# Routed factors of a mixture of experts: spread over partitions by transfers from DRAM, one row to 32 partitions, in place of three bf16 parts and a selection product on TensorE

## The chip, the core and the metric

One Trainium2 chip, of which the program uses one core. The metric is device microseconds of one execution of the whole program, from 4096 tokens in DRAM to 4096 tokens in DRAM. The kernel before takes 2495.28 us (median of 3 runs, 2491.68 to 2496.5).

## The reference, cut to what matters

```python
x = x + attention(layernorm(x), ...)                 # (8, 512, 128), 16 heads; untouched by the change
x = x + ffn(layernorm(x), ...)

def ffn(x, Wr, br, Wup, bup, Wgate, bgate, Wdown, bdown):    # 64 experts, hidden size 32 each
    router_scores = softmax(xt @ Wr + br)                    # 4096 tokens x 64 experts
    fs = grouped_routing_scores(router_scores)               # the routed factors: most are zero
    up   = einsum('td,edh->teh', xt, Wup) + bup
    gate = einsum('td,edh->teh', xt, Wgate) + bgate
    h = silu(up) * gate * fs[:, :, None]                     # one factor for the 32 hidden columns of an expert
    return einsum('teh,ehd->td', h, Wdown) + fs @ bdown      # fs is divided by its sum over the experts
```

All experts are computed for all tokens; the routing enters as the factor `fs`. The kernel leaves `fs` undivided until the end and divides the result by the sum of factors of each token.

## The kernel before, in words

Three stages follow one another. **Attention** (to about 1917 us) fills most of the time. **Selection** (to about 2100 us) sorts and counts the router scores on VectorE and ends with `routed` (128 x 2048, kept in the tensor k3T): partition `half * 64 + e` holds the factors of expert `e` for the 2048 tokens of one half. It comes in two pieces: columns 0 to 511 first (flag `routed_ready` 1), the other 1536 later (`routed_ready` 2).

The **expert stage** is the one that changes. It goes over 8 blocks of 512 tokens (4 rounds `jj`, 2 halves each), and in each block over 16 tiles `m`. A tile is 4 experts x 32 hidden columns = 128 partitions, by 512 tokens: 128 tiles in all, numbered `n` = 0 to 31 in a round. For each tile:

- TensorE, `up` (lines 1217 to 1233): product with Wup into PSUM bank `s` (L1225), with Wgate into bank `2 + s` (L1227), and the **selection product** into bank `4 + s` (L1231). The last multiplies a 96 x 128 matrix of ones and zeros, `selw`, with `fsel`, 96 x 512 in bf16: 32 experts' factors, three times, as three bf16 parts that add up to the fp32 factor. Its result is the factor of the tile's 4 experts, each on 32 partitions.
- ScalarE: `silu(up + b)` (L769).
- VectorE: `gateT` = (gate + b) * silu (L1752), then `hT` = gateT * bank `4 + s` (L1760).
- TensorE, `down` (lines 1235 to 1251): four products of `hT` with Wdown, accumulated in bank 6 (L1248). At `m` = 0 it first does eight small products for the sum of the factors (L1241) and for `fs @ bdown` (L1244).

TensorE's order is written by hand: `up` of the next tile stands ahead of `down` of this one. `up` of tile n waits for the buffers of tile n - 2 (`act_up`, `gate_mul`, `h_ready`); `down` waits for `h_ready` of its tile.

The bf16 parts are made on VectorE in five steps (`split`, L1732 to L1744) among the tiles of the block before, and moved by SyncE (`place`, lines 388 to 398), six transfers of 32 partitions x 512 bf16 for each block, from `fpart` to `fsel`, both parts of the tensor `prob`. After a block VectorE scales the result (L1769 to L1771), GpSimd adds the residual (L506), and SyncE stores it to `out_x` (L407). Before the stage SyncE loads the experts' weights and `selw` (L386), one transfer after the other.

```python
            def block_of(jj, last):
                for n in range(2 * HT):
                    if n + 1 < 2 * HT:
                        up(jj, n + 1)
                    elif not last:
                        up(jj + 1, 0)
                    down(jj, n)
```

Of the kernel before, what the change touches and what calls it, by code (L numbers as in the profile page):

```python
# [18 lines left out]
F32 = mybir.dt.float32  # L19
BF16 = mybir.dt.bfloat16  # L20
I32 = mybir.dt.int32
ALU = mybir.AluOpType
# [3 lines left out]
P = 128  # L26
B, T, C = 8, 512, 128
# [7 lines left out]
TT = T // P  # L35
NU = HPG * TT
EXPERTS, HID, GROUP, TOPK = 64, 32, 64, 16
NTOK = B * T
HALF = NTOK // 2
# [3 lines left out]
EPT = P // HID  # L43
SORT = 32
NBLK = B // 2
# [59 lines left out]
def build(nc, x, w_cat, w_imp, w_gate, g_q, g_kv, w_q, dqn_t, dkn_t, w_dv, w_wink, w_winv, w_selk, w_selv, w_proj,  # L105
          w_r, b_r, w_up, b_up, w_gt, b_gt, w_dn, b_dn, consts, bits, select, out):
    with ExitStack() as ctx:
# [3 lines left out]
        def flag(name, per=1, base=0):  # L111
            return Flag(ctx.enter_context(nc.semaphore(name)), per, base)
# [3 lines left out]
        def bank(i):  # L116
            return banks[:, i, :]
# [35 lines left out]
        wdn = part(P, HT * C)  # L153
        selw = part(P, HT * P // 2).bitcast(BF16).rearrange("p (n c) -> p n c", n=HT)

# [73 lines left out]
        def turned_tile(qt):  # L229
# [29 lines left out]
        fblk = [p2T, xnT]  # L259
        frest = [p2[:].rearrange("p a b -> p (a b)"), attT[:]]  # L260
        fpart = prob[:, 0].rearrange("p a b -> p (a b)").bitcast(BF16)[:, 0:3 * T].rearrange("p (i c) -> p i c", i=3)

        fsel = prob[0:3 * SORT, 1].rearrange("p a b -> p (a b)").bitcast(BF16)\
            .rearrange("p (s g c) -> p s g c", s=2, g=EXPERTS // SORT)
        yout = [xn, sq]
        yrec = sb("yrec", [P, 2, TT])

        def K(name, rows=slice(0, P)):
# [53 lines left out]

        fblk_ready, fpart_ready, fsplit, placed = (flag("fblk_ready", 2), flag("fpart_ready", 2), flag("fsplit", 8),
                                                   flag("placed", 2 * 6 * 16))
        pe_up, act_up, pe_gt, pe_f, gate_mul, h_ready, pe_dn = (
            flag("pe_up", 2 * HT), flag("act_up", 2 * HT), flag("pe_gt", 2 * HT), flag("pe_f", 2 * HT),
            flag("gate_mul", 2 * HT, base=1), flag("h_ready", 2 * HT), flag("pe_dn", 2 * HT, base=1))
        dve_e = flag("dve_e", 4)
# [14 lines left out]
        ]  # L343
        loads_experts = [(wup, w_up), (wgt, w_gt), (selw[0:3 * SORT], select),
                         (wdn.rearrange("p (m c) -> p m c", m=HT), w_dn.rearrange("(m p) c -> p m c", p=P))]

        @block.sync
        def _(sp):
# [38 lines left out]

            def place(jj, half):

                for i in range(3):  # L390
                    if i < 2:
                        sp.wait_ge(fsplit.sem, fsplit.at(jj, half * 4 + 2 * i + 1))
                    else:
                        sp.wait_ge(fpart_ready.sem, fpart_ready.at(jj, half + 1))
# [5 lines left out]
            def block_of(jj, last):  # L400
                for half in range(2):
                    if half == 0:
                        place(jj, 1)
                    elif not last:
                        place(jj + 1, 0)
                    sp.wait_ge(y_ready.sem, y_ready.at(jj, half + 1))
                    sp.dma_start(out.rearrange("(b t p) c -> b p t c", t=TT, p=P)[half * NBLK + jj],  # L407
                                 yout[half][:]).then_inc(stored.sem, 16)

            place(0, 0)  # L410
            with sp.Fori(0, NBLK - 1) as jj:
                block_of(jj, False)
            block_of(NBLK - 1, True)
            sp.wait_ge(stored.sem, 16 * B + stored.base)

# [357 lines left out]
        def _(pe):  # L773
# [493 lines left out]
        def _(dve):  # L1267
            dve.memset(carrier[:], 0.0)
            for f in (gate_mul, y_scaled, presorted):
                dve.sem_inc(f.sem, f.base)  # L1270
# [451 lines left out]

            def split(jj, half, k, rows_of_block=None):

                rows = slice(half * EXPERTS, (half + 1) * EXPERTS)
                f = rows_of_block if rows_of_block is not None else fblk[half][rows, :]
                r1, r2 = frest[0][rows], frest[1][rows]
                n = half * 4 + k
                if k == 0 and rows_of_block is None:
                    dve.wait_ge(fblk_ready.sem, fblk_ready.at(jj, half + 1))  # L1730
                if k == 0:
                    dve.tensor_copy(fpart[rows, 0], f).then_inc(fsplit.sem, 1)  # L1732
                if k == 1:
                    dve.wait_ge(fsplit.sem, fsplit.at(jj, n))
                    dve.tensor_tensor(r1, f, fpart[rows, 0], ALU.subtract).then_inc(fsplit.sem, 1)
                if k == 2:
                    dve.wait_ge(fsplit.sem, fsplit.at(jj, n))
                    dve.tensor_copy(fpart[rows, 1], r1).then_inc(fsplit.sem, 1)
                if k == 3:
                    dve.wait_ge(fsplit.sem, fsplit.at(jj, n))  # L1740
                    dve.tensor_tensor(r2, r1, fpart[rows, 1], ALU.subtract).then_inc(fsplit.sem, 1)
                if k == 4:
                    dve.wait_ge(fsplit.sem, fsplit.at(jj, n))
                    dve.tensor_copy(fpart[rows, 2], r2).then_inc(fpart_ready.sem, 1)  # L1744

            def block_of(jj, last):
                step = Chain(dve, dve_e, jj)
                for n in range(2 * HT):
# [4 lines left out]
                                             ALU.add, ALU.mult).then_inc(gate_mul.sem, 1)  # L1753
                    dve.wait_ge(pe_f.sem, pe_f.at(jj, n + 1))
                    dve.wait_ge(gate_mul.sem, gate_mul.at(jj, n + 1))
                    if n >= 2:
                        dve.wait_ge(pe_dn.sem, pe_dn.at(jj, n - 1))
                    else:
                        dve.wait_ge(pe_dn.sem, pe_dn.at(jj, 0))
                    dve.tensor_tensor(hT[:, n % 2], gateT[:, n % 2], bank(4 + n % 2), ALU.mult)\  # L1760
                        .then_inc(h_ready.sem, 1)
                    if 2 <= m < 7 and half == 0:
                        split(jj, 1, m - 2)
                    if 2 <= m < 7 and half == 1 and not last:
                        split(jj + 1, 0, m - 2)
                    if m == HT - 1:
# [8 lines left out]

            dve.wait_ge(routed_ready.sem, 1)
            for k in range(5):
                split(0, 0, k, routed[0:EXPERTS, 0:T])
            with dve.Fori(0, NBLK - 1) as jj:
# [34 lines left out]
def constants():  # L1814
# [23 lines left out]
    bits = np.tile(np.concatenate([np.arange(1, CAND + 1) << s for s in SCORE_ROUNDS]), (P, 1)).astype(np.int32)  # L1838
    expert = np.arange(HT)[:, None] * EPT + lane[None, :] // HID
    sel = (np.arange(3 * SORT)[:, None, None] % SORT == expert[None] % SORT) * 1.0  # L1840
    return cst, bits, sel

# [41 lines left out]
```

## Time and profile before

| | |
|---|---|
| median of the runs | 2495.28 us |
| lowest, highest run | 2491.68, 2496.5 us |
| span of the profiled execution, first to last instruction | 2490.8 us |
| own time of the profiled execution | not listed apart; the median is 4.5 us above its span |
| TensorE busy in the span | 2184.3 us (88%) |
| VectorE busy | 1938.4 us (78%) |
| transfers, over the span | 24.50 MB, mean 10 GB/s |
| first matmul of the expert stage after the selection | 2107.21 us |
| last matmul of the expert stage begins | 2484.41 us |

Times inside the trace count from the start of the span. "Busy" sums durations of instructions. Matmuls overlap one another, so what a matmul costs its engine is the distance from its start to the next start, not its duration. The granted TensorE clock is 1.00 at full speed (2.4 GHz) and 0.50 at half (1.2 GHz). A transfer is cut into packets, which up to 16 DMA engines carry; "share of 16 engines" is the packets' time over the window, divided by 16.

### The profile page before, as it was taken

How to read it: one execution, taken by the hardware profiler on the slowest of the kernel's cores; microseconds unless marked ns; L12 is line 12 of the kernel's file. 1: busy time of each engine (PE TensorE's matmuls, PEld its weight loads, DVE VectorE, ACT ScalarE, POOL GpSimd, SP SyncE). 2: the span in 40 equal slices, each digit the busy share in tenths (PEclk: the TensorE clock that was granted, in tenths of full speed). 3: DMA queues.
4: the chain of work that ended last, by engine and by line, in shares of the span. 5: the costliest groups of instructions: out<-in, count | busy, mean ns of one | idle time of the engine just before them, and what ended most of it. 6: DMA issues, size and time to landing. Idle time of an engine off the chain costs nothing.

```text
span 2490.8 us, 47441 instructions
## 1 busy us (share of the span) xinstructions
PE 2184.3 (88%) x16176; PEld 1470.7 (59%) x16176; DVE 1938.4 (78%) x4182; ACT 1108.8 (45%) x3106; POOL 903.2 (36%) x753
## 2 busy tenths in 40 slices
PE   4899999999999999999999999999997003999999
PEld 3566666666666666666666666666664002666665
DVE  4578779978987898789879978988887997555554
ACT  2455555555555555555455545555553000222222
POOL 1354444444544454444444444545453000000000
PEclk9899999999999999999999999999998555999999
DMA  3000000000000000000000000000001200000000
GB/s 103 1 2 1 2 8 2 1 4 8 2 1 4 8 2 3 6 4 1 4 8 1 1 4 8 2 1 4 8 2 38 90 0 4 11 8 12 10 9 9
DMA packets 17821, 24.50 MB, mean 10 GB/s; under 512 B 4336, under 2 KB 11248, under 8 KB 17328
## 3 DMA queue, kind: packets, MB, share of 16 engines
q1 hardware_dynamic: 17584, 21.48, 3.1%
q8 instruction: 131, 2.15, 0.4%
q14 instruction: 106, 0.87, 0.1%
HBM read 13.87 MB, written 6.03 MB: 8 GB/s over the span
## 4 chain that ended last, share of the span: by engine, by line
PE 58%; DVE 27%; issue 10%; POOL 2%; ACT 2%; DVEq 0%; DMA 0%; SPq 0%; POOLq 0%; ACTq 0%
PE banks L920 14%; PE banks L936 8%; PE banks L953 5%; PE banks L1248 4%; PE banks L1225 4%; PE banks L1227 4%; PE banks L838 3%; DVE nmax L1425 3%; DVE pTe L1444 3%; PE banks L842 2%; DVE pTo L1444 2%; POOL prob L424 2%; PE banks L849 2%; DVE qT L1800 2%; DVE qT L1801 1%
## 5 line engine op out<-in xcount | busy, mean ns | idle before, releaser
L424 POOL TENSOR_TENSOR prob<-prob,rec 128x768 f32<-128x768 f32 (+3 forms) x480 | 621.5, 1295 | 550.7 <-DVE rec L1434 550.6
L630 ACT ACTIVATE prob<-banks,nmax 128x384 f32<-128x384 f32 (+3 forms) x960 | 507.2, 535 | 429.0 <-DVE nmax L1425 427.3
L1425 DVE TENSOR_REDUCE nmax<-banks 128x2 f32<-128x768 f32 (+3 forms) x512 | 417.3, 815 | 99.3 <-PE banks L922 97.8
L936 PEld LDWEIGHTS banks<-cst,prob 128*128 128x128 f32 x2496 | 286.9, 143 | 186.0 <-issue 109.5
L936 PE MATMUL banks<-cst,prob 128*128 128x128 f32 x2496 | 361.3, 277 | 37.5 <-DVE pTe L1444 16.9
L920 PE MATMUL banks<-k3T,qT 128*128 128x128 f32 (+3 forms) x1024 | 390.1, 463 | 0.0
L920 PE MATMUL banks<-k1T,qT 128*128 128x128 f32 (+3 forms) x1024 | 372.8, 446 | 16.3 <-issue 16.1
L1444 DVE COPY pTo<-banks 128x512 f32<-128x512 f32 (+1 forms) x256 | 243.4, 951 | 73.4 <-PE banks L936 71.9
L430 POOL TENSOR_TENSOR qk<-ra,rb 128x512 f32<-128x512 f32 x128 | 173.7, 1357 | 277.6 <-DVE rb L1310 277.6
L922 PE MATMUL banks<-maskb,identb 128*128 128x128 bf16 x1024 | 225.1, 220 | 0.0
L769 ACT ACTIVATE pTe<-banks,bup 128x512 f32<-128x512 f32 x128 | 88.0, 687 | 298.9 <-PE banks L1225 298.9
L1752 DVE SCALAR_TENSOR_TENSOR pTe<-banks,bgt,pTe 128x512 f32<-128x512 f32 x128 | 95.9, 749 | 145.2 <-PE banks L1227 145.2
L920 PEld LDWEIGHTS banks<-k3T,qT 128*128 128x128 f32 x1024 | 155.6, 192 | 87.9 <-issue 71.5
L1444 DVE COPY pTe<-banks 128x256 f32<-128x256 f32 (+1 forms) x256 | 174.8, 683 | 35.5 <-PE banks L936 34.9
L920 PEld LDWEIGHTS banks<-k1T,qT 128*128 128x128 f32 x1024 | 161.1, 191 | 56.4 <-issue 30.7
L630 ACT ACTIVATION_READ_ACCUMULATOR prob<-banks,nmax 128x1 f32 x960 | 191.4, 199 | 0.0
L922 PEld LDWEIGHTS banks<-maskb,identb 128*128 128x128 bf16 x1024 | 101.1, 99 | 101.7 <-issue 61.1
L1248 PEld LDWEIGHTS banks<-wide,pTe 128*128 128x128 f32 x1024 | 134.0, 192 | 43.5 <-issue 39.4
L838 PE MATMUL banks<-wide,nqT 96*128 96x512 f32 x256 | 148.2, 663 | 0.9 <-ACT k1n L548 0.8
L1248 PE MATMUL banks<-wide,pTe 128*128 128x128 f32 x1024 | 135.1, 275 | 0.5 <-DVE pTe L1760 0.5
L1225 PE MATMUL banks<-pTo,wide 128*128 (+1 forms) x256 | 133.1, 602 | 0.0
L1207 PE MATMUL banks<-cnt,cst 128*128 128x15 f32 (+1 forms) x26 | 7.9, 382 | 142.2 <-DVE cnt L1659 131.8
(256 smaller groups left out, 3566.9 us busy)
## 6 DMA issues: line engine op xcount, KB each, us to landing
x2dram<-attT SPq DMA_DIRECT2D x8, 256.0 KB, 2.0
pTo<-x2dram SPq DMA_DIRECT2D x1, 2048.0 KB, 9.6
prob<-prob SPq DMA_DIRECT2D x48, 32.0 KB, 1.8
wide<-in_w_up SPq DMA_DIRECT2D x1, 1024.0 KB, 11.6
wide<-in_w_gt SPq DMA_DIRECT2D x1, 1024.0 KB, 13.5
out_x<-xn SPq DMA_DIRECT2D x4, 256.0 KB, 2.3
out_x<-sq SPq DMA_DIRECT2D x4, 256.0 KB, 2.3
score_dram<-probT SPq DMA_DIRECT2D x7, 128.0 KB, 2.3
```

The source lines that it names most:

```text
L424: pool.tensor_tensor(p, p, rec[:, u % 2].unsqueeze(2).to_broadcast([P, 2, span(u)]), ALU.mult)\
L430: pool.tensor_tensor(qk[:, t % 2, :, KVL:KVL + ROPE], ra[:], rb[:], ALU.add).then_inc(rope_sum.sem, 1)
L630: ins = act.activation(probs(u)[:, a], score_tiles(u)[:, a], ACT.Exp, bias=nmax[:, u % 2, a:a + 1], accum_out=den[:, u % 2, a:a + 1])
L838: pe.matmul(side_b, nqT[:, tile(t)], wq[:, gn * HPG * HD:(gn + 1) * HPG * HD], start=True, stop=True)\
L920: pe.matmul(out_[:, a], qT[:, par, h, tile(qt)], keys[:, 0:W], start=True, stop=False, skip_group_check=True)
L922: mm = pe.matmul(out_[:, a, tile(qt)], identb[:], maskb[:], start=False, stop=True, skip_group_check=True)
L936: mm = pe.transpose(turn_tiles(u)[:, a, tile(kb)], probs(u)[:, a, tile(kb)], ident)
L953: mm = pe.matmul(bank(6)[h * VD:(h + 1) * VD, tile(qt)], v13[:, g % 2, a, kb, h], turned_tile(qt)[:, h, a, tile(kb)], start=False, stop=(a ...
L1225: pe.matmul(bank(s), wup[:, m * P:(m + 1) * P], x2nT[:, cols], start=True, stop=True)\
L1248: mm = pe.matmul(bank(6)[:, t * C:(t + 1) * C], hT[:, n % 2, t * P:(t + 1) * P], wdn[:, m * C:(m + 1) * C], start=False, stop=(m == HT - 1 ...
L1425: dve.tensor_reduce(nmax[:, u % 2], score_tiles(u), AX.X, ALU.max, negate=True).then_inc(maxed.sem, 1)
L1444: dve.tensor_copy(turned_tile(qt)[:, h, :, 0:span(u)], turn_tiles(u))\
```

## The change

The factors stay fp32 and leave TensorE. SyncE stores `routed` to a DRAM tensor `f_dram` (2 halves x 64 experts x 2048 tokens) in two pieces as they become ready. For each tile it then issues one transfer, `spread`: its source are the 4 rows of the tile's experts, 512 tokens (2 KB) each, every row read 32 times (a step of 0 over 32); its destination is a 128 x 512 fp32 slot. The slots form a ring of four (`FRING`), in the tensor `prob`. The transfer for tile n is issued when `hT` of tile n - 4 has been computed, and signals a semaphore of its slot, `f_back[n % 4]`. VectorE multiplies with the slot in place of the PSUM bank. The selection product, the splitting, the six placing transfers of a block, the matrix `selw` and its load are gone, and `up` doesn't wait for `h_ready` any more. The stores of the result stand between the spreads of tile 5 and 6 of the next block.

```diff
-SORT = 32
+FRING = 4
+        f_dram = nc.dram_tensor("f_dram", (2, EXPERTS, HALF), F32, kind="Internal").ap()
...
+        fring = flat(prob[:]).rearrange("p (n c) -> p n c", c=T)
+
+        def f_slot(n):
+            return fring[:, (n % FRING + FRING) % (FRING + 2)]
...
-        loads_experts = [(wup, w_up), (wgt, w_gt), (selw[0:3 * SORT], select),
+        loads_experts = [(wup, w_up), (wgt, w_gt),
...
-            def place(jj, half):
-
-                for i in range(3):
...
-                    for e in range(EXPERTS // SORT):
-                        a = half * EXPERTS + e * SORT
-                        sp.dma_start(fsel[i * SORT:(i + 1) * SORT, half, e], fpart[a:a + SORT, i])\
-                            .then_inc(placed.sem, 16)
...
+            def spread(jj, n):
+
+                half, m = divmod(n, HT)
+                sp.wait_ge(h_ready.sem, h_ready.at(jj, n + 1 - FRING))
+                rows = f_dram[half, m * EPT:(m + 1) * EPT, bass.ds(jj * T, T)]
+                sp.dma_start(f_slot(n), rows.unsqueeze(1).to_broadcast([EPT, HID, T]))\
+                    .then_inc(f_back[n % FRING].sem, 16)
...
+            f_rows = f_dram.rearrange("h e c -> (h e) c")
+            sp.wait_ge(routed_ready.sem, 1)
+            sp.dma_start(f_rows[:, 0:T], routed[:, 0:T]).then_inc(f_kept.sem, 16)
+            sp.wait_ge(f_kept.sem, 16)
+            spread(0, 0)
+            spread(0, 1)
+            sp.wait_ge(routed_ready.sem, 2)
+            sp.dma_start(f_rows[:, T:HALF], routed[:, T:HALF]).then_inc(f_kept.sem, 16)
+            for n in range(2, 2 * HT):
+                spread(0, n)
+                if n == HT + 5:
+                    keep_y(0, 0)
...
             def up(jj, n):
...
-                    pe.wait_ge(h_ready.sem, h_ready.at(jj, n - 1))
...
-                if m == 0:
-                    pe.wait_ge(placed.sem, placed.at(jj, (half + 1) * 96))
-                mm = pe.matmul(bank(4 + s), selw[0:3 * SORT, m], fsel[:, half, m * EPT // SORT],
-                               start=True, stop=True)
-                mm.then_inc(pe_f.sem, 1)
...
-                    dve.wait_ge(pe_f.sem, pe_f.at(jj, n + 1))
+                    back = f_back[n % FRING]
+                    dve.wait_ge(back.sem, back.at(jj, 16 * (n // FRING + 1)))
...
-                    dve.tensor_tensor(hT[:, n % 2], gateT[:, n % 2], bank(4 + n % 2), ALU.mult)\
+                    dve.tensor_tensor(hT[:, n % 2], gateT[:, n % 2], f_slot(n), ALU.mult)\
                         .then_inc(h_ready.sem, 1)
-                    if 2 <= m < 7 and half == 0:
-                        split(jj, 1, m - 2)
-                    if 2 <= m < 7 and half == 1 and not last:
-                        split(jj + 1, 0, m - 2)
```

On TensorE, at two neighbouring tiles within a block, the program before has these rows (`wide` holds the weights, `pTo` the tokens, `pTe` the tiles `hT`; `prob` holds `fsel`):

```order
L1225 MATMUL banks<-pTo,wide 128x512 [waits h_ready,gate_mul]
L1227 MATMUL banks<-pTo,wide 128x512
L1231 MATMUL banks<-prob,wide 128x512
L1248 MATMUL banks<-wide,pTe 128x128 [waits h_ready]
L1248 MATMUL banks<-wide,pTe 128x128 x3
```

The same place in the changed program:

```order
L1232 MATMUL banks<-pTo,wide 128x512 [waits gate_mul]
L1234 MATMUL banks<-pTo,wide 128x512
L1248 REGISTER_ALU
L1250 MATMUL banks<-wide,pTe 128x128 [waits h_ready]
L1250 MATMUL banks<-wide,pTe 128x128 x3
```

The selection product is gone from each tile, and nothing else of TensorE's order moves.

On SyncE, from the last loads of the weights on, the program before has these rows:

```order
L386 DMA wide<-in_w_gt 128x2048
L386 DMA wide<-in_select 96x2048
L386 DMA wide<-in_w_dn 128x16x128
L397 DMA prob<-prob 32x512 [waits fsplit]
L397 DMA prob<-prob 32x512
L397 DMA prob<-prob 32x512 [waits fsplit]
L397 DMA prob<-prob 32x512
L397 DMA prob<-prob 32x512 [waits fpart_ready]
L397 DMA prob<-prob 32x512
```

And the changed program (`k3T` holds `routed`):

```order
L386 DMA wide<-in_w_gt 128x2048
L386 DMA wide<-in_w_dn 128x16x128
L403 DMA f_dram<-k3T 128x512 [waits routed_ready]
L393 DMA prob<-f_dram 128x1x512 [waits h_ready,f_kept]
L393 DMA prob<-f_dram 128x1x512 [waits h_ready]
L408 DMA f_dram<-k3T 128x1536 [waits routed_ready]
L393 DMA prob<-f_dram 128x1x512 [waits h_ready] x20
L398 DMA out_x<-xn 128x4x128 [waits y_ready]
L393 DMA prob<-f_dram 128x1x512 [waits h_ready] x10
```

Six transfers of 32 KB for each block become sixteen of 256 KB, and the first of them waits for a store to DRAM. The shape shown is that of the destination.

## Rows read from the trace of the kernel before

**Rows 1.** The page, sections 1 and 2: busy time, and the span in 40 slices.

```profile
span 2490.8 us, 47441 instructions
PE 2184.3 (88%) x16176; PEld 1470.7 (59%) x16176; DVE 1938.4 (78%) x4182; ACT 1108.8 (45%) x3106; POOL 903.2 (36%) x753
DMA  3000000000000000000000000000001200000000
```

**Rows 2.** Windows: engines' busy time, granted clock, DMA share, GB/s.

```profile
2070.00:2100.00 30.00, 7.74 (x19) 4.53 (x18) 25.75 (x46) 3.98 (x4) 2.11 (x1) 0.50 0.00 0
2250.00:2300.00 50.00, 50.00 (x238) 31.59 (x237) 27.45 (x44) 13.07 (x19) 2.02 (x3) 1.00 0.03 9
```

**Rows 3.** Timeline of one tile: start us, duration us, engine, line.

```profile
2201.22 0.69 DVE L1760 TENSOR_TENSOR pTe<-pTe,banks 128x512 f32<-128x512 f32 x1
...
2201.34 1.02 PE L1225 MATMUL banks<-pTo,wide 128*128 x2
...
2202.20 1.02 PE L1227 MATMUL banks<-pTo,wide 128*128 x2
...
2203.06 0.38 PE L1231 MATMUL banks<-prob,wide 96*128 96x512 bf16 x1
...
2203.28 1.05 PE L1248 MATMUL banks<-wide,pTe 128*128 128x128 f32 x8
...
2204.17 1.02 PE L1225 MATMUL banks<-pTo,wide 128*128 x2
```

**Rows 4.** Groups by line, 2050 us to the end: busy, mean ns, idle before.

```profile
L1231 PE MATMUL banks<-prob,wide 96*128 96x512 bf16 x128 | 49.2, 385 | 13.4 <-DMA prob<-prob 13.4
L1741 DVE TENSOR_TENSOR attT<-p,prob 64x512 f32<-64x512 f32 x8 | 5.5, 684 | 0.2
```

**Rows 5.** Timeline, the first tiles of the expert stage.

```profile
2097.08 0.75 DVE L1719 SCALAR_TENSOR_TENSOR k3T<-qT,rs,k3T 128x512 f32<-128x512 f32 x1
...
2107.21 0.61 PE L1231 MATMUL banks<-prob,wide 96*128 96x512 bf16 x1 [13.43 <-DMA prob<-prob]
...
2107.72 2.07 PE L1225 MATMUL banks<-pTo,wide 128*128 x2
...
2109.58 1.91 PE L1227 MATMUL banks<-pTo,wide 128*128 x2
...
2111.28 0.63 PE L1231 MATMUL banks<-prob,wide 96*128 96x512 bf16 x1
...
2111.71 1.22 PE L1241 MATMUL banks<-cst,p2T 128*128 128x1 f32 x8
```

**Rows 6.** Timeline, a block's first tile, and the end of the stage.

```profile
2206.11 0.95 PE L1241 MATMUL banks<-cst,p2T 128*128 128x1 f32 x8
...
2207.89 0.28 PE L1248 MATMUL banks<-wide,pTe 128*128 128x128 f32 x1
...
2483.67 0.69 DVE L1760 TENSOR_TENSOR pTe<-pTe,banks 128x512 f32<-128x512 f32 x1
...
2484.41 1.16 PE L1248 MATMUL banks<-wide,pTe 128*128 128x128 f32 x8 [0.51 <-DVE pTe L1760]
```

**Rows 7.** DMA, window 348 to 352: one store of 128 partitions x 2 KB.

```profile
DMA packets 144, 0.26 MB, mean 66 GB/s; under 512 B 16, under 2 KB 16, under 8 KB 144
q1 hardware_dynamic: 144, 0.26, 17.0%
x2dram<-attT SPq DMA_DIRECT2D x1, 256.0 KB, 2.0
```

**Rows 8.** DMA, window 1932 to 1936: loads in 2 KB packets to 128 partitions.

```profile
q1 hardware_dynamic: 724, 1.48, 101.0%
```

**Rows 9.** DMA, window 1920.5 to 1923.5: loads of 2 KB packets to 64 partitions.

```profile
q1 hardware_dynamic: 339, 0.63, 105.1%
```

**Rows 10.** DMA, window 2160.8 to 2163: one store of the result (512 B packets).

```profile
q1 hardware_dynamic: 528, 0.26, 38.4%
```

**Rows 11.** DMA share in 40 slices of 50 ns, window 348.9 to 350.9.

```profile
DMA  0000796979969699962100000000000000000000
```

**Rows 12.** SyncE's queue, issues of transfers: start us, duration us.

```profile
1930.47 0.80 SPq L386 DMA_DIRECT2D wide<-in_select  x1
...
2160.08 0.42 SPq L407 DMA_DIRECT2D out_x<-xn  x1
```

More of the change, by code:

```diff
@@ L105, in build @@
 def build(nc, x, w_cat, w_imp, w_gate, g_q, g_kv, w_q, dqn_t, dkn_t, w_dv, w_wink, w_winv, w_selk, w_selv, w_proj,
-          w_r, b_r, w_up, b_up, w_gt, b_gt, w_dn, b_dn, consts, bits, select, out):
+          w_r, b_r, w_up, b_up, w_gt, b_gt, w_dn, b_dn, consts, bits, out):
     with ExitStack() as ctx:
@@ L153, in build @@
         wdn = part(P, HT * C)
-        selw = part(P, HT * P // 2).bitcast(BF16).rearrange("p (n c) -> p n c", n=HT)
         xn = sb("xn", [P, TT, C])
@@ L259, in build @@
         fblk = [p2T, xnT]
[L260 to L264, printed above, removed]
+        fring = flat(prob[:]).rearrange("p (n c) -> p n c", c=T)
+        def f_slot(n):
+            return fring[:, (n % FRING + FRING) % (FRING + 2)]
         yout = [xn, sq]
@@ L321, in build @@
         above_ready, above_counted, routed_ready = flag("above_ready"), flag("above_counted"), flag("routed_ready")
[L323 to L327, printed above, removed]
+        fblk_ready, f_kept = flag("fblk_ready", 2), flag("f_kept")
+        f_back = [flag(f"f_back{i}", 16 * 2 * HT // FRING) for i in range(FRING)]
+        pe_up, act_up, pe_gt, gate_mul, h_ready, pe_dn = (
+            flag("pe_up", 2 * HT), flag("act_up", 2 * HT), flag("pe_gt", 2 * HT),
+            flag("gate_mul", 2 * HT, base=1), flag("h_ready", 2 * HT, base=FRING), flag("pe_dn", 2 * HT, base=1))
         dve_e = flag("dve_e", 4)
@@ L400, in block_of @@
[L400 to L412, printed above, removed]
@@ L413, in _, with keep_y @@
-            block_of(NBLK - 1, True)
+            def spread(jj, n):
[4 more added lines that the diff above has]
+                    .then_inc(f_back[n % FRING].sem, 16)
+            def keep_y(jj, half):
+                sp.wait_ge(y_ready.sem, y_ready.at(jj, half + 1))
+                sp.dma_start(out.rearrange("(b t p) c -> b p t c", t=TT, p=P)[half * NBLK + jj],
+                             yout[half][:]).then_inc(stored.sem, 16)
@@ L414, in _ @@
+            sp.wait_ge(f_kept.sem, 32)
+            with sp.Fori(1, NBLK) as jj:
+                for n in range(2 * HT):
+                    spread(jj, n)
+                    if n == 5:
+                        keep_y(jj - 1, 1)
+                    if n == HT + 5:
+                        keep_y(jj, 0)
+            keep_y(NBLK - 1, 1)
             sp.wait_ge(stored.sem, 16 * B + stored.base)
@@ L1268, in _ @@
             dve.memset(carrier[:], 0.0)
-            for f in (gate_mul, y_scaled, presorted):
+            for f in (gate_mul, h_ready, y_scaled, presorted):
                 dve.sem_inc(f.sem, f.base)
@@ L1720, in _ @@
                     .then_inc(routed_ready.sem, 1)
[L1723 to L1744, printed above, removed]
             def block_of(jj, last):
@@ L1774, in block_of @@
                 step.close()
-            dve.wait_ge(routed_ready.sem, 1)
-            for k in range(5):
-                split(0, 0, k, routed[0:EXPERTS, 0:T])
             with dve.Fori(0, NBLK - 1) as jj:
@@ L1838, in constants @@
     bits = np.tile(np.concatenate([np.arange(1, CAND + 1) << s for s in SCORE_ROUNDS]), (P, 1)).astype(np.int32)
-    expert = np.arange(HT)[:, None] * EPT + lane[None, :] // HID
-    sel = (np.arange(3 * SORT)[:, None, None] % SORT == expert[None] % SORT) * 1.0
-    return cst, bits, sel
+    return cst, bits
 def kernel(**inputs):
-    import ml_dtypes
     import concourse.bacc as _bacc
@@ L1851 @@
     F = lambda n: w["L0_ffn_" + n]
-    cst, bits, sel = constants()
+    cst, bits = constants()
     def rope_first(m):
@@ L1871 @@
         "w_dn": F("Wdown").reshape(EXPERTS * HID, C), "b_dn": F("bdown"),
-        "consts": cst, "bits": bits, "select": sel.astype(ml_dtypes.bfloat16),
+        "consts": cst, "bits": bits,
     }
```

4 lines of the change are left out of this document (removed).

## The prediction

> **What bounds the kernel now.** I read the page first: the span is 2490.8 us, TensorE is busy for 88% of it, and the DMA engines are nearly idle after the first slices [rows 1]. The change touches only the last stage, so the rest of the reading is there. The windows show TensorE busy for all of 50.00 us at the full clock, VectorE for 27.45, ScalarE for 13.07, and 0.03 of the DMA engines [rows 2]: TensorE bounds the stage. The timeline of one tile gives its pace. From one L1225 to the next are 4.17 - 1.34 = 2.83 us, which divide into 0.86 (L1225), 0.86 (L1227), 0.22 (L1231) and 0.89 (L1248) [rows 3]. The group of L1231 says 49.2 us busy, 385 ns each [rows 4]; since matmuls overlap, only the distance of 0.22 us is what taking it away can give. A block's first tile has the small products besides, from 2206.11 to 2207.89, 1.78 us [rows 6]. Check: 127 x 2.83 + 8 x 1.78 = 373.6 us, and from the first small products at 2111.71 [rows 5] to the last `down` at 2484.41 [rows 6] are 372.7.
>
> **The sum, TensorE's side.** Removed: 128 x 0.22 = 28.2 us, leaving 2.61 us a tile. The multiplication on VectorE reads SBUF where it read PSUM; it took 0.69 us [rows 3], and one with both operands in SBUF takes 0.68 (L1741) [rows 4], so nothing. `hT` was ready at 2201.91 and its `down` began at 2203.28 [rows 3], so 1.4 us of slack shrink to 1.15. The splitting lay in VectorE's idle time (27.45 of 50 us busy [rows 2]); the load of `selw` was issued at 1930.47 [rows 12], 177 us before its use. Both are worth nothing. The wait for `h_ready` in `up` was always met.
>
> **The start.** The first piece of `routed` is ready at 2097.83 [rows 5]. Now comes a store of 256 KB, which lands in 2.0 us like the one in [rows 7]: 2100.0. A spread then needs 1.3 us (those 2.0 without the 0.7 in which packets moved) and its packets' time. TensorE used to wait for the placed parts until 2107.21 [rows 5]; most of that goes, so the first `hT` comes some 4 us earlier than before. The second piece (768 KB) goes between the spreads of tiles 1 and 2 and costs the queue some 2 us, once, beside work.
>
> **The sum, the transfers' side.** This is where the change is decided. A spread is 128 packets of 2 KB. One of that kind costs 0.170 x 4 us x 16 / 128 = 85 ns on its engine in a store [rows 7], 1.010 x 4 x 16 / 724 = 89 ns in full-rate loads [rows 8]. Dealt to 16 engines that is 8 x 0.085 = 0.7 us a tile, well hidden. But the source of the spread is `[4, 32, 512]`, where every transfer of the trace has an outer dimension of 32 or more on both sides and used all 16 engines (16 small packets beside 128 in [rows 7], one for each). Engines can be dealt only what divides the outer rows of both sides; if four rows go to four engines, each carries 32 packets. The bounds of a packet are then:
> - 85 ns, if four engines never disturb each other: 32 x 0.085 = 2.72 us a tile;
> - 149 ns (1.051 x 3 x 16 / 339), what loads to 64 partitions pay [rows 9]: 32 x 0.149 = 4.77 us.
>
> In those loads all engines were busy and each ran at nearly half its rate. So partitions share ways in, and two engines that meet in one halve each other. Four engines with 32 neighbouring partitions each walk through them in the same order, and transfers start within one slice of 50 ns of each other [rows 11]. Two of them that start together on ways that the lower 64 partitions share meet at every step, and equal sharing keeps them together. I take 140 ns, near the upper end, as these two are in the state of [rows 9], with a tenth off for steps out of time: an estimate. That is 32 x 0.140 = 4.48 us; a store of the result adds 0.384 x 2.2 x 16 / 16 / 16 = 0.05 us a tile [rows 10]: **4.53 us a tile**, against 2.61 for TensorE. The transfer becomes the bound; the small products (1.78 us) hide in it. SyncE's issue (0.42 us [rows 12]) doesn't bound: with four slots three spreads are queued. What waits: VectorE stands at L1740 for the slot, behind it stands the gate of the next tile, TensorE waits for `hT`, and SyncE issues the spread of tile n + 4 only then.
>
> The Trainium skill, "DMA: Bandwidth & Descriptors", section "Rules for kernel authors", has the first step as a rule against this change: "an outermost dim of size c < 16 — e.g. a leading zero-stride broadcast of c copies — confines the whole DMA to at most c engines". By the rule it is four engines, so between 2.77 and 4.82 us a tile; without it 2.61. No transfer of this trace can show it.
>
> The second step has a page too, "SBUF — State Buffer", section "Door 1: The DMA port swizzle": partitions 32 apart share a port, and 0 to 63 cover eight of sixteen. By this map the first two engines would be on the same port at each packet, the last two likewise. The 64-partition loads agree: 149 ns against 89 [rows 8, 9].
>
> **Adding up.** First landing 2100.0 + 1.3 + 4.5 = 2105.8. Last landing 127 x 4.53 = 575.3 later: 2681.1. From the last L1760 to the end of the span were 2490.8 - 2483.7 = 7.1 us [rows 6]: 2688.2. The sum is against the profiled execution's span; the median of the runs is 4.5 us above it, which I add: **2693 us**, 8% slower.
>
> **The rivals.**
> - *Four engines that don't meet* (faster). If one of each pair leads by a few packets, or the packets are dealt to partitions in another order, each costs 85 to 89 ns. Pace 2.77 to 2.90 us. First landing 2104.0; 2104.0 + 127 x 2.77 + 7.1 + 4.5 = 2467; with 2.90, 2484. TensorE needs 127 x 2.61 + 7 x 1.78 = 344 us, less than the 352 of the transfers, so they still bound. It decides as long as a packet takes under 90 ns; the old time returns at some 2.98 us a tile (93 ns). For it: a lead, once there, isn't given back. Against: [rows 9, 11].
> - *Sixteen engines* (faster): the split isn't bound to four rows. TensorE's 344 us, after a first `hT` at 2102.7 and some 2.2 us for a start at the half clock (the clock was half until 2111.7, 4.4 us after work began [rows 5]): 2449, plus 6.4 from the last `down` [rows 6] and 4.5: 2460. For it: only that every transfer seen used sixteen. A rule that would break the tie from the trace alone is missing, and here the page weighs against it.
> - *The clock falls too* (slower still). In the selection TensorE was mostly idle at clock 0.50 [rows 2]. Waiting 1.9 of 4.5 us a tile, it may be granted that again. Its two large products then take 3.56 us (2107.72 to 2111.28 [rows 5]) in place of 1.72, and `down` 1.78: 5.34 a tile, 2105.8 + 678 + 11.6 = 2795. Against: at that pace it would be busy all the time, which in this trace goes with the full clock.
>
> That the change doesn't do what it says is no case: the order shows the product gone and 128 spreads.
>
> **Chances.** Four engines that meet (the clock falling or not): 0.53. Four that don't: 0.29. Sixteen: 0.18. The likeliest gives the time, 2693; its own range is 2599 (meeting half of the time: 117 ns, 3.80 us a tile) to 2780. The range for 8 in 10 leaves out the sixteen engines and the last of the clock case, and takes in both bounds of four engines: 2466 to 2780. About 0.2% (5 us) is what a measurement of this kernel can tell from no change. Faster: 0.18 and nearly all of 0.29, with a slow tail of it and a mild form of meeting at no change: 0.44, 0.04 and 0.52.
>
> **What would show it.** Right: the DMA engines at about a quarter (4 of 16) in every slice of the stage; packets of a spread 132 in number, not 144, and near 140 ns each; from issue to landing far over 2 us; VectorE's waits before L1740 on `prob<-f_dram`; TensorE busy near 60%. With engines that don't meet: the quarter still there, packets at 85 to 89 ns, tiles at 2.8 us. Wrong in the first step: 144 packets, landing in about 2 us, TensorE busy for all of each window and tiles at 2.61 us. If the tiles come at over 5 us, look at the granted clock; if the first `hT` comes after 2108, the store to DRAM costs more than its 2.0 us.

## The result, and the profile after

The changed kernel takes 2460.94 us (median of 4 runs, 2458.21 to 2466.95) against 2494.84 us before (now the median of 4 runs, too): a ratio of 0.9871, 95% interval 0.9855 to 0.9887. It is 1.3% faster. I had forecast 2693 us and a range of 2466 to 2780; both the forecast and the range are wrong. The time is that of the two rivals on the other side, 2460 and 2467 us, and the trace tells which.

The page, with span, busy time and DMA share in 40 slices, answers to [rows 1]:

```profile
span 2465.2 us, 47491 instructions
PE 2163.1 (88%) x16048; PEld 1461.8 (59%) x16048; DVE 1922.9 (78%) x4142; ACT 1107.3 (45%) x3106; POOL 905.4 (37%) x753
DMA  4000000000000000000000000000000300222222
```

128 matmuls are gone, and the DMA engines show a 2 in each slice of the stage: a quarter of sixteen. The profiled execution took 2466.95 us, 1.75 more than its span; the 4.5 that I had added was 2.7 too much for that execution.

The window in the middle of the stage answers to [rows 2]:

```profile
2250.00:2300.00 50.00, 50.00 (x241) 32.44 (x240) 27.96 (x40) 14.21 (x20) 2.29 (x2) 1.00 0.28 102
```

TensorE is busy for all of it, as before. The timeline of one tile answers to [rows 3]:

```profile
2302.79 1.02 PE L1232 MATMUL banks<-pTo,wide 128*128 x2
2302.89 0.69 DVE L1740 TENSOR_TENSOR pTe<-pTe,prob 128x512 f32<-128x512 f32 x1
...
2303.66 1.02 PE L1234 MATMUL banks<-pTo,wide 128*128 x2
...
2304.51 1.05 PE L1250 MATMUL banks<-wide,pTe 128*128 128x128 f32 x8
...
2305.40 1.02 PE L1232 MATMUL banks<-pTo,wide 128*128 x2
```

One L1232 to the next is 2.61 us, in 0.87, 0.85 and 0.89: the 2.83 of before less the product's distance of 0.22. `hT` is ready at 2303.58, and its `down` begins at 2304.51.

The DMA view of the stage (2095 to 2465), then that of 2300 to 2304, with packets, bytes and share:

```profile
DMA packets 21420, 36.86 MB, mean 100 GB/s; under 512 B 672, under 2 KB 4768, under 8 KB 21408
...
out_x<-xn SPq DMA_DIRECT2D x4, 256.0 KB, 9.1
```

```profile
DMA packets 200, 0.40 MB, mean 100 GB/s; under 512 B 5, under 2 KB 5, under 8 KB 200
q1 hardware_dynamic: 200, 0.40, 26.3%
```

The small packets are one for each engine of a transfer. 10 transfers (8 results, 2 stores of factors) account for 160; the other 512 are **four for each of 128 spreads**. So four engines carry a spread, 32 packets each. A packet takes 0.263 x 4 x 16 / 200 = 84 ns, the price of [rows 7], not 140. Where VectorE waits for one spread after the other, a spread takes 2.67 to 2.68 us. A result now lands 9.1 us after its issue where it took 2.3: it stands behind the spreads, and nobody waits for it.

The list of waits in the stage, and the first tiles, which answer to [rows 5]:

```profile
DVE pTe L1740 <- DMA prob<-f_dram: 42.4, 55, 2.9
```

```profile
2100.51 0.75 DVE L1721 SCALAR_TENSOR_TENSOR k3T<-qT,rs,k3T 128x512 f32<-128x512 f32 x1
...
2103.72 1.28 SPq L393 DMA_DIRECT2D prob<-f_dram  x2
...
2108.67 0.69 DVE L1740 TENSOR_TENSOR pTe<-pTe,prob 128x512 f32<-128x512 f32 x1 [2.93 <-DMA prob<-f_dram]
...
2109.41 2.08 PE L1250 MATMUL banks<-wide,pTe 128*128 128x128 f32 x8 [2.19 <-DVE pTe L1740]
2111.28 1.91 PE L1232 MATMUL banks<-pTo,wide 128*128 x2
...
2112.99 1.53 PE L1234 MATMUL banks<-pTo,wide 128*128 x2
...
2114.35 1.05 PE L1250 MATMUL banks<-wide,pTe 128*128 128x128 f32 x8
```

The first `down` of the kernel before, for comparison:

```profile
2113.76 1.06 PE L1248 MATMUL banks<-wide,pTe 128*128 128x128 f32 x8
```

VectorE waits for a slot at 55 of 128 tiles, but TensorE feels little of it. The first `down` begins 8.2 us after the first piece of the factors is ready (2101.26); before it was 15.9 (2097.83 to 2113.76). Only part of this is the factors' way. The first `hT` is ready 8.1 us after the factors (2109.36), before 10.9 (2108.71). The other 5 us are work of TensorE that no longer stands between the factors and the first `down`: before, `up` of tile 1 (from 2107.72, at half clock) and the small products (from 2111.71) stood in TensorE's order behind the selection product of tile 0, which waited for the parts; now `up` of tile 1 runs at 2096.98, ahead of the factors, and the small products from 2103.61, while the first spread is under way.

Since the first piece of the factors is ready anywhere from 2095.2 to 2103.9 us in these runs, I compare the stage by itself: from the end of the first L1721 (or its like) to the end of the span, of the profiled execution of each kernel below.

| kernel | median, us | stage, us | ready to first `down` | first to last `down` |
|---|---|---|---|---|
| before | 2494.84 | 393.0 | 15.9 | 370.7 |
| changed | 2460.94 | 363.9 | 8.2 | 349.4 |
| changed, again | 2463.79 | 363.9 | 8.2 | 349.3 |
| no product (e6) | 2469.65 | 368.5 | 16.0 | 346.2 |
| tiny spreads (e4) | 2459.35 | 361.5 | 8.2 | 346.9 |
| sixteen engines (e1) | 2459.19 | 359.3 | 7.5 | 345.4 |
| late store (e2) | 2462.78 | 362.4 | 8.2 | 347.8 |
| both (e3) | 2456.16 | 358.7 | 7.5 | 344.8 |
| ring of two (e7) | 2509.67 | 406.5 | 8.2 | 391.3 |
| two engines (e5) | 2807.02 | 704.8 | 11.1 | 686.4 |

The stage is 29.1 us shorter. The product's distance is 28.2, the start gives 7.8, and 6.9 go back between the first and the last `down` (349.4 against 370.7 - 28.2 = 342.5).

Of these 6.9 us, 5.3 are lost in the first block: 47.0 us from its first `down` to the small products of the next block, where 16 x 2.61 are 41.8. The first tile takes 4.94 us. TensorE's granted clock is 0.50 from 2103.8 to 2114.0; before the change it rose at 2112.3, ahead of the first `down`, so part of the earlier start is paid back here. The second tile takes 4.03, and most others come 2.66 to 2.75 us apart, at the spreads' pace. The chain of work that ended last runs through the spreads up to the end of that block (start us, us, what):

```profile
2105.55 11.90 DMA prob<-f_dram
2118.35 9.87 DMA prob<-f_dram
2129.12 9.80 DMA prob<-f_dram
2139.83 10.35 DMA prob<-f_dram
2151.10 1.16 PE banks L1250 x8
```

So in the first block the transfers bound. The five blocks from 2156 to 2374 take 43.54 or 43.55 us each, which is TensorE's 16 x 2.61 + 1.78; there TensorE bounds. VectorE's waits for slots fall from 21.6 us in the first block to 4.3, 3.1, 2.3, 1.6 and 0.8 in those five, and are 4.6 and 4.1 in the last two. The two sides are close: 2.67 us a spread against 2.61 a tile, with 1.78 more once in 16 tiles.

### The profile page after: what moved, and what is told of

It reads as the page before. It is cut to its first block, busy times and chain, and to the rows that moved or that the text cites. A ratio compares the mean times of both kernels' runs of the same rounds, so it can differ in the third digit from the quotient of the medians.

```text
span 2465.2 us, 47491 instructions
## 1 busy us (share of the span) xinstructions
PE 2163.1 (88%) x16048; PEld 1461.8 (59%) x16048; DVE 1922.9 (78%) x4142; ACT 1107.3 (45%) x3106; POOL 905.4 (37%) x753
## 4 chain that ended last, share of the span: by engine, by line
PE 56%; DVE 27%; issue 10%; POOL 2%; ACT 2%; DMA 2%; DVEq 0%; SPq 0%; POOLq 0%; ACTq 0%
PE banks L928 14%; PE banks L944 8%; PE banks L961 5%; PE banks L1250 4%; PE banks L1232 3%; PE banks L1234 3%; PE banks L846 3%; DVE nmax L1427 3%; DVE pTe L1446 3%; PE banks L850 2%; DVE pTo L1446 2%; DMA prob<-f_dram 2%; POOL prob L432 2%; PE banks L857 2%; DVE qT L1773 2%
## 5 line engine op out<-in xcount | busy, mean ns | idle before, releaser
L1232 PE MATMUL banks<-pTo,wide 128*128 (+1 forms) x256 | 133.0, 601 | 0.0
```

## The experiments

**Transfers alone, first set.** All computation is left out; SyncE issues transfers of one form, waits for all, and goes on to the next form. For instance, two engines on the lower 64 partitions:

```diff
+            for j in range(8):
+                go(buf[0:64, j], row[2 * j:2 * j + 2].unsqueeze(1).to_broadcast([2, 32, T]))
+            done()
```

> Only transfers, nothing is computed: the output is a copy of what they brought. Each form in packets of 2 KB read from DRAM rows 8 KB apart. If engines in neighbouring runs of 32 partitions share a way in and meet there (my prediction's second step), then two engines on partitions 0 to 31 and 32 to 63 need about 149 ns a packet (4.8 us for a transfer of 32 packets an engine) and on 32 to 63 and 64 to 95 about 85 ns (2.7 us). If ways are shared but they don't stay in step, both forms take 2.7 us, and only partitions 0 and 1, one engine each, 48 packets, take about 7 us against 4 us for partitions 31 and 32. If no way is shared by a pair at all, all of these take 85 ns a packet, and 16 engines on 64 partitions come out at 149 ns for another reason.

GB/s in 40 slices. Below, partitions share a "way in" when two engines that write to them get the rate of one together. The window 0 to 24 holds the kernel's form (four engines), 24 to 46 two engines on partitions 0 to 31 and 32 to 63, and 68 to 90 first the end of the form before, then partitions 0 and 1, then 31 and 32, then four engines on 0 to 3:

```profile
GB/s 0 0 0 14 48 99 102 99 99 102 102 102 99 106 96 109 96 109 96 109 96 102 102 102 102 99 106 99 102 102 102 102 99 106 99 106 99 102 79 0
```

```profile
GB/s 0 0 37 52 52 48 48 45 52 52 48 52 52 48 52 52 48 52 48 52 52 48 52 52 48 52 52 48 52 48 52 52 48 52 52 48 52 52 48 45
```

```profile
GB/s 52 22 0 15 45 37 22 22 26 26 22 26 26 22 26 26 15 0 0 0 11 48 52 52 52 48 52 41 0 0 30 89 26 26 22 30 30 26 30 26
```

An engine's packets start some 81 ns apart, which is 25 GB/s. The pair that I expected to meet runs at twice that. Yet ways in are shared: partitions 0 and 1 together get 26 GB/s where 31 and 32 get 52, and four engines on 0 to 3 get 26 to 30. So sharing is real, and the walks of 32 partitions escape it. Two forms that the lines don't show: four engines on partitions 0 to 63, 16 each, got 101 GB/s, and sixteen engines there 166.

**Transfers alone, second set.** One partition for each engine, at several distances; then single transfers, each waited for.

```diff
+            for a, b in ((0, 32), (0, 64), (0, 4), (0, 2)):
+                go(buf[a:b + 1:b - a, 0:48], row[0:2].unsqueeze(1).to_broadcast([2, 48, T]))
+                done()
```

> Only transfers, as in the first of this kind. Two engines with one partition each, 48 packets of 2 KB each: on 0 and 2 they share a way (as 0 and 1 did, 26 GB/s in all, 7.5 us). If 0 and 32 share one, they take 7.5 us as well, and the runs of 32 partitions escaped by being out of step; if 0 and 32 don't share, 4 us, and my map was wrong. 0 and 64, 0 and 4: 4 us. Then four single transfers to partitions 0 to 63 from two engines, each waited for, so that the two start together: if being in step costs, each takes 4.8 us of packets and not 2.7. Then sixteen engines: eight transfers of 128 different rows run at 370 GB/s as in the trace of the kernel before; with 4 rows repeated 32 times, or 8 rows 16 times, they run at the same rate if only the partitions matter, and below 200 GB/s if many engines that read few rows disturb each other.

The window 0 to 10 is the pair 0 and 32. The window 38.4 to 40 is the start of one single transfer to partitions 0 to 63, in slices of 40 ns:

```profile
GB/s 0 0 0 0 0 0 0 0 16 0 0 33 49 49 33 33 16 25 25 16 33 16 33 16 33 16 25 25 16 33 16 33 16 33 16 25 25 16 33 16
```

```profile
GB/s 0 0 0 0 0 0 0 0 0 0 0 0 0 0 0 0 0 0 102 0 0 102 0 102 0 102 0 102 0 102 0 102 0 102 0 102 0 102 0 102
```

0 and 32 share a way (25 GB/s together); 0 and 64 don't (52), nor do 0 and 4 (51). The map behind my second step is right. The single transfer shows that the two engines do start together: both packets begin in the same 40 ns, and again every 80 ns. So they were in step, on partitions that share a way, and lost nothing: the four single transfers take 2.7 to 3.4 us, and none the 4.8 of packets that I expected if being in step cost. That leaves either another order of the partitions, or that a short meeting is free.

The pair 0 and 32 shows how a short meeting can be free. In the first of the two lines it moves 49 GB/s from 3.0 to 3.5 us and only then falls to 25: after the first packet, the next eight of each engine take 84 ns, and from the eleventh on they take 176 to 188. Some 16 KB an engine go in at the full rate before the shared way slows it, and a walk brings only 8 KB (4 partitions of 2 KB) to a way before it goes on.

The last forms of this set have sixteen engines. Eight transfers of 128 rows, 8 KB apart, came to 173 GB/s by bytes over time, where I expected 370; 4 rows read 32 times each, the form of e1 below, to 160, and 8 rows 16 times to 171.

**Transfers alone, third set.** Rows of 16 KB, so that each engine stays eight times as long on a partition.

```diff
+                go(wide[0:128:32, s], big[2 * s:2 * s + 2].unsqueeze(1).to_broadcast([2, 2, 8 * T]))
...
+            go(wide[0:64, 0], big[0:2].unsqueeze(1).to_broadcast([2, 32, 8 * T]))
```

> Only transfers. Two engines, rows of 16 KB, so that each stays on a partition eight times as long. First six transfers of two rows to partitions 0, 32, 64 and 96, each row twice; then six of two rows to partitions 0, 8, ... 56, each four times; then one to partitions 0 to 63, each row 32 times; then one row each to 0 and 32. If each engine takes a neighbouring run (0 and 32 for the first engine), the first form runs at 51 GB/s and the second meets at every row (0 with 32, 8 with 40) and runs at 26. If rows are dealt in turn, the first form meets (0 with 32) and the second doesn't. If meetings on a shared way cost only when both stay there for long, the third form runs at 26 GB/s where 2 KB rows ran at 51. If the walks of two engines never coincide for some other reason, the third stays at 51. The last is 26 in any case. Then sixteen engines, eight transfers each: 128 rows 8 KB apart (slow in the run before, some 175 GB/s), 128 rows in one piece of memory, and 64 such rows to 64 partitions: if the distance of the rows made it slow, the second runs at about 370; the third at 200, as in the trace of the kernel before, where the partitions limit.

Partitions 0, 32, 64 and 96 ran at 48 GB/s (0.39 MB in 8.2 us), so each engine has a neighbouring run. The eight partitions 8 apart ran at 47, where I expected 26 for neighbouring runs. Their single packets say why: they begin in step and slow (1336, 848, 696 and 892 ns for the first four of one engine), then the engines come out of step by 0.49 us and each packet takes 611 ns, with only 0.12 us of it on the same way as the other engine's. So engines can also slip past each other. The third form, partitions 0 to 63, begins in this window at 30.6 us, and came to 29 GB/s over its 36.4 us:

```profile
GB/s 55 55 55 55 55 55 55 55 55 55 55 55 55 27 0 0 0 55 0 55 0 55 0 55 0 55 0 55 0 55 0 55 0 55 27 27 27 27 27 27
```

The same partitions, the same two engines: 51 GB/s with rows of 2 KB, 29 with rows of 16 KB. The order isn't what saves the short rows; they do meet.

**Transfers alone, fourth set.** The lengths between, on partitions 0 to 63, and the distance of rows in DRAM for sixteen engines (since the third set had 128 rows 8 KB apart at 171 GB/s and neighbouring rows at 292).

```diff
+            for a in (2, 4, 8):
+                big = x.rearrange("(r k) c -> r (k c)", k=4 * a)
+                go(buf[0:64, 0:a].rearrange("p a c -> p (a c)"), big[0:2].unsqueeze(1).to_broadcast([2, 32, a * T]))
+                done()
```

> Only transfers. First eight loads of 128 rows of 2 KB to 128 partitions on sixteen engines, in four forms: the same 128 neighbouring rows each time; neighbouring rows, others each time; rows 8 KB apart, two sets in turn; rows 4 KB apart, four sets in turn. If the distance of the rows made the slow loads slow, the first two run at 340 GB/s, the third at 175. If reading the same rows again did it, the first is slow as well and the third is faster than 175. Then two engines to partitions 0 to 63 with each row of 4, 8 and 16 KB read 32 times. With 2 KB rows they ran at 51 GB/s, with 16 KB rows at about 28. If a meeting costs nothing while it is short, the loss begins somewhere between; if it starts at once with any longer row, 4 KB is at 28 already.

The window 40 to 105, 1.6 us a slice: the end of 4 KB rows, then 8 KB (44 to 60), then 16 KB (62 to 98), then the store of the output:

```profile
GB/s 48 20 10 30 30 30 30 35 35 40 35 35 10 20 40 20 40 20 20 40 20 20 40 20 30 30 30 30 30 30 30 40 20 40 20 10 262 383 484 161
```

By bytes over time: 4 KB rows 44 GB/s, 8 KB 33, 16 KB 29, beside 51 for 2 KB. There is no loss when each engine brings 8 KB to a shared way before it goes on, a small one at 16 KB, and nearly the whole at 64 KB (25 would be the whole). In the kernel it brings 4 x 2 KB.

The short meetings are taken up, and the engines also slip past each other. In the single transfers of the second set the first 18 packets of the two engines start within 20 ns of each other and take about 84 ns (the first of a transfer aside), so the meetings themselves are taken up. Then single packets take 130, and at the end one engine is some two packets (0.17 us) behind the other. What takes the short meetings up, these runs don't show.

With sixteen engines, by bytes over time: the same neighbouring rows again and again 311 GB/s, others each time 317, rows 8 KB apart in two sets in turn 298, rows 4 KB apart in four sets 251. Neither a distance of 8 KB nor the repetition makes a load slow by itself; only together they were (171 to 173). I leave that open.

**e6, the product alone.** The kernel before, without the product for 14 of 16 tiles of each block; the factors of those tiles are stale.

```diff
+                if m > 1:
+                    return
                 mm = pe.matmul(bank(4 + s), selw[0:3 * SORT, m], fsel[:, half, m * EPT // SORT],
...
-                    dve.wait_ge(pe_f.sem, pe_f.at(jj, n + 1))
+                    if m < 2:
+                        dve.wait_ge(pe_f.sem, pe_f.at(jj, 2 * half + m + 1))
```

> The kernel before with the selection product left in only for the first two tiles of each block (112 of 128 gone); the other tiles multiply with stale factors. Splitting, placing and all else stay. If a matmul is worth the distance to the next start, 0.22 us, this gains 112 x 0.22 = 24.6 us: about 2469 us, and the changed kernel's other 9 us come from its start. If it is worth its duration, 0.385 us, 43 us: 2451. If VectorE or the waits behind it take over, less than 20 us.

2469.65 us, 24.4 less than the kernel before on that chip (2494.06, ratio 0.9903, 0.9888 to 0.9917). The stage is 24.5 shorter. A block in the middle of the stage takes 43.99 us in place of 47.07, which is 3.08 = 14 x 0.22. A matmul in a full queue is worth the distance to the next start.

**e4, the transfers' weight.** From the fifth on a spread brings 4 partitions, so most factors are stale.

```diff
+                if isinstance(jj, int) and n < FRING:
...
+                else:
+                    sp.dma_start(f_slot(n)[0:EPT], rows).then_inc(f_back[n % FRING].sem, 16)
```

> After its first four, each spread brings 4 partitions of 2 KB instead of 128, so most factors are stale ones: what is left is the time that TensorE sets. If the changed kernel is bound by TensorE with a few us of waits for slots, this takes about 2457 us, 3 to 4 us less. If transfers hold it back at nearly each tile (VectorE waited 42 us for them), it gains more, down to 2450.

2459.35 us (0.9868, 0.9843 to 0.9894); the stage is 2.4 us shorter than with whole spreads. VectorE waited 42 us for slots, and that cost 2.4: the wait of an engine with slack isn't time.

**e1, sixteen engines.** The weights' columns are laid out with the expert innermost, so the source has 32 outer rows; the output is the same.

```diff
-                sp.dma_start(f_slot(n), rows.unsqueeze(1).to_broadcast([EPT, HID, T]))\
+                sp.dma_start(f_slot(n), rows.unsqueeze(0).to_broadcast([HID, EPT, T]))\
```

> The hidden columns of a tile are laid out with the expert innermost, so that the spread's source is 32 repeats of 4 rows and can go to 16 engines. If the outer count sets the number of engines, each spread has 16 small packets, lands in 2 to 2.5 us, the first tile starts 2.5 us earlier and no tile waits: about 2455 us, 6 us less than the changed kernel. If the number of engines had nothing to do with it, no difference.

2459.19 us (0.9866, 0.9844 to 0.9887). Its waits in the stage, and its transfers from 2300 to 2350:

```profile
DVE pTe L1740 <- DMA prob<-f_dram: 2.6, 2, 2.2
```

```profile
DMA packets 3249, 5.22 MB, mean 104 GB/s; under 512 B 318, under 2 KB 830, under 8 KB 3249
prob<-f_dram SPq DMA_DIRECT2D x19, 256.0 KB, 3.6
```

318 small packets for 19 or 20 spreads and a result: sixteen each. The outer count sets the engines, and the waits are gone (2.6 us for 42.4). The stage is 4.7 us shorter (the medians of the whole time, 2459.19 and 2460.94 us, are closer than the runs of either). Two parts of what I expected failed: a spread lands in 3.6 us and not in 2 to 2.5, and the first `down` begins 0.7 us earlier and not 2.5. The transfers alone had 141 and 160 GB/s for this form (first and second set), not sixteen times an engine's 25.

**e5, two engines.** Two of the tile's four rows are read 64 times each, so the factors of two experts are left out.

```diff
-                sp.dma_start(f_slot(n), rows.unsqueeze(1).to_broadcast([EPT, HID, T]))\
+                sp.dma_start(f_slot(n), rows[0:2].unsqueeze(1).to_broadcast([2, 2 * HID, T]))\
```

> Two rows are read 64 times each in place of four rows 32 times: the same bytes, with the factors of two experts of the four. If the outer count sets the number of engines, two carry 64 packets of 84 ns each, 5.4 us a tile: the transfers bound the stage, the last lands near 2800, and the kernel takes about 2800 us, DMA share 2 of 16, TensorE busy about half of the time. If TensorE's clock falls to half under such gaps, 5.3 us of TensorE's work a tile come on top in part, and it is 2820 or more. If the outer count sets nothing: 2461 us.

2807.02 us. Waits, and two windows:

```profile
DVE pTe L1740 <- DMA prob<-f_dram: 500.5, 128, 5.9
```

```profile
2200.00:2250.00 50.00, 30.88 (x125) 18.40 (x124) 12.75 (x19) 6.18 (x9) 0.00 (x0) 0.93 0.15 54
2300.00:2350.00 50.00, 34.73 (x111) 19.27 (x109) 12.28 (x18) 6.87 (x10) 0.00 (x0) 0.82 0.15 54
```

Now the transfers bound: 64 packets of 84 ns are 5.38 us a tile, 5.35 is the pace seen, and with one packet's price the time came out within 7 us of what I wrote. TensorE waits a third of the time. Its granted clock goes to and fro between 1.00 and 0.50, which gives the windows' means of 0.93 and 0.82; the transfers hide that.

**e2, e3, and the changed kernel again,** on one chip. The store of the second piece goes behind the spread of tile 7:

```diff
             sp.wait_ge(routed_ready.sem, 2)
-            sp.dma_start(f_rows[:, T:HALF], routed[:, T:HALF]).then_inc(f_kept.sem, 16)
             for n in range(2, 2 * HT):
                 spread(0, n)
+                if n == 7:
+                    sp.dma_start(f_rows[:, T:HALF], routed[:, T:HALF]).then_inc(f_kept.sem, 16)
```

> The changed kernel with the store of the second piece of the factors (768 KB) moved from ahead of the spread of tile 2 to behind that of tile 7. If that store holds up tiles 1 to 3, about 2 to 3 us less than the changed kernel. If the start is bound by the half clock anyway, the same within 1 us.

> The changed kernel, on the same chip as the other three: 2461 us.

2462.78 us, against 2463.79 for the changed kernel again (2461 expected): the stage is 1.5 shorter where I expected 2 to 3, and the times overlap. With e1's layout as well:

> Hidden columns innermost by expert (16 engines a spread) and the late store together. If four engines and the early store each cost waits at the start only, the two remove the same waits: 2 us less than sixteen engines alone at most, about 2457 us. If the gains are apart, 2454.

2456.16 us (0.9859, 0.9843 to 0.9876), the best of all; the stage is 5.2 us shorter than the changed kernel's, and 344.8 us from first to last `down` are within 1 us of what TensorE needs (127 x 2.61 + 7 x 1.78 = 344).

**e7, a ring of two.**

```diff
-FRING = 4
+FRING = 2
...
-            return fring[:, (n % FRING + FRING) % (FRING + 2)]
+            return fring[:, 4 + n % FRING]
```

> Two slots in place of four. The next spread is issued some 0.7 us after the last one landed and needs 1.3 us to its first packet, while the other slot's packets take 2.7 us: if that is all, the engines never run dry and the time is the same, 2461 us. If the time from issue to first packet or the semaphores cost over 2 us, each tile gets longer by the rest: 2500 us or more.

2509.67 us, ratio 1.0056 (1.0036 to 1.0076), slower than before the change:

```profile
DVE pTe L1740 <- DMA prob<-f_dram: 171.7, 118, 3.0
```

First to last `down` is 391.3 us. Without 7 x 1.78 that is 2.98 us a tile, so a slot comes round in 5.96. Of these 2.7 are packets and 0.7 is VectorE, and some 2.5 us are the way from `hT` to the first packet and from the last packet to VectorE. I had put 1.3 for it, which covers its first part alone: the changed kernel's first spread takes 1.4 us from its issue to its first packet, and some 0.8 us from its last packet to VectorE.

## Why the prediction was wrong, step by step

- *TensorE's side*: right. 0.22 us a tile, and e6 measured it. 2.61 us is the pace seen. The slack of `hT` is 0.93 us, where I had 1.15.
- *The start*: right in direction, mis-sized. The first `hT` comes 2.8 us earlier after the factors, where I had some 4: the store landed in 2.4 us and not 2.0, and the spread needed 2.3 us beside its packets and not 1.3 (4.95 us from 2103.72 to 2108.67, with 2.7 of packets). But the first `down` comes 7.8 us earlier. I had overlooked that `up` of tile 1 and the small products, which stood behind the arrival of the parts in [rows 5], would now run ahead of it. Some 2.3 us of the gain return, as the first tile now runs at half clock.
- *Four engines*: right, and not more than argued before. Now shown three times: 4 small packets a spread, 16 with 32 outer rows, and 5.4 us a tile with 2. The rule of the Trainium skill ("DMA: Bandwidth & Descriptors", "Rules for kernel authors") holds here. Four engines in place of sixteen cost 4.7 us of a stage of 363.9, and made nothing slower than before.
- ***"I take 140 ns, near the upper end"***: this step failed. A packet costs 84 ns, the lower bound, so a spread is 32 x 84 ns = 2.69 us where I had 4.48 (2.67 to 2.68 seen), just about TensorE's pace of 2.61 in place of far above. From it came the bound by transfers, the 8% and the sign. The facts under it stand: partitions 32 apart share a way (25 against 52 GB/s), and two engines do start within 40 ns. The inference failed. "Equal sharing keeps them together" takes it that two engines on one way halve at once, and the load in [rows 9] as two engines that walk; whereas meetings of 8 KB at a time cost nothing, and only long ones halve (51 GB/s with 2 KB rows, 29 with 16 KB rows). I took a price from a row where the load was steady, and used it where it came in short turns.
- *"The transfer becomes the bound"*: only in the first block (the chain runs through the spreads up to 2151). With spreads of 2.67 us and small products once in 16 tiles, TensorE's 43.54 us a block bound five of the other seven.
- *2467 for the rival*: nearest to what happened. Its price of a packet holds, and without its condition: engines in step pay nothing either. That the transfers still bound at 2.77 us a tile held only in the first block; from the first to the last L1740 are 349.4 us, where it had 351.8. Of its 6 us too much, 2.7 are the wrong distance between span and time. That the rival with sixteen engines (2460) lies nearest to the measured time is luck: four carried the spreads.
- *The clock falls too*: not here (1.00 from 2114.0 on); partly with two engines.

The range left out sixteen engines at 2460 and cut just above what four that don't meet in fact reach. Two mechanisms stood within 7 us of each other on one side, with 0.47 between them, and the range went through the middle.

## What to carry to other kernels

Count the engines of a transfer from the outer dimension of both sides, in the trace by its small packets, and multiply the packets on one of them by the price of a packet: 32 x 84 ns tells the pace to a few hundredths of a microsecond (2.69 against 2.67). Compare that with the pace of the bounding engine, and give the ring enough slots for the 2 to 3 us that aren't packets: four kept the engines busy without a gap, and two made the stage 42.6 us longer. When something is brought forward, look also at what else of the bounding engine's order had stood behind it. Take a matmul out of a full queue for its distance to the next start, not for its duration.

## What I had not expected of the hardware

- Two engines in step on partitions that share a way lose nothing with 2 KB rows (51 GB/s), and with 4, 8 and 16 KB rows fall to 44, 33 and 29 GB/s. On one partition each, 0 and 32, they get 25, but only after some ten packets of 2 KB at the full rate.
- Sixteen engines that load the same 128 rows 8 KB apart eight times run at 171 to 173 GB/s; either property alone leaves 298 to 311.
- Between one multiplication with a slot and the next with the same slot lie some 2.5 us beside the spread's packets, where the ring is short.
